# Half-row copies of V on ScalarE, another order at the ends of rows, and a prologue in another order

### Which function is being tuned?

```python
x = L0_attn_x                                # (8, 512, 256), fp32
xn = (x - mean) / sqrt(var + 1e-5)           # over the last axis

# attention: 32 heads, 8 key/value heads, head size 64
q, k, v = xn @ Wq, xn @ Wk, xn @ Wv;  q, k = rope(q, k)
scores = einsum(q, k) / 8, masked to (j <= i) & (i - j < 128)
attn = softmax(scores) @ v @ Wo

# feed-forward: 1024 hidden
h = fwht(xn * SU_ug) / 64
h = silu(h @ W_gate.T * scale_gate) * (h @ W_up.T * scale_up)
ffn = fwht(h * SU_dp) / 64 @ W_down.T * scale_down

out = x + attn + ffn
```

### What does the change do?

1. `value_mix`, two copies of 64 partitions, moves from VectorE to ScalarE and to other places in its queue.
2. The next row's transposed input is made in slots 22 and 24 and no longer both in 22, and ScalarE reads each one in its unit. In the last unit of a row, each fill comes ahead of its transposes.
3. The output of a row is stored in two halves.
4. In the prologue, the signs have a semaphore of their own and are loaded earlier, normalisation comes ahead of the signs, TensorE first multiplies three zero tiles, and the fold of the gate and up weights stands between the projections of k and q.
5. The splits of wq part 1, of wv and of the down weights move behind the first products of row 0.

```diff
@@ -77,7 +77,7 @@
-    WQ_SPLIT_IN_FFN = {1: 2, 3: 3}
+    WQ_SPLIT_IN_FFN = {2: 2, 6: 3}
     WQ_SPLIT_SLOT = {2: 4, 8: 5, 12: 6, 16: 7}
@@ -89,14 +89,14 @@
         found = []
+        if n in (X_SLOT, X_SLOT + 2) and b + 1 < BATCH:
+            found.append(("x", b + 1, 0, (n - X_SLOT) // 2))
         if n in (1, 3):
...
             found.append(("wo", b, *WO_SLOTS[n]))
-        if n == X_SLOT and b + 1 < BATCH:
-            found += [("x", b + 1, 0, c) for c in range(CT)]
         return found
@@ -228,7 +228,9 @@
         had_in = sem("had_in")
+        signs_in = sem("signs_in")
         consts_in = sem("consts_in")
+        warm_in = sem("warm_in")
         wk_in = sem("wk_in")
@@ -309,7 +311,7 @@
-        CONSTS = 5
+        CONSTS = 3
@@ -443,11 +445,13 @@
                     load_wo(b + 1, 1)
-                wait_apart(sp, "sp", wo_added, (b + 1) * 2 * NKV + 2 * NKV)
-                sp.dma_start(out[b, :, :].rearrange("(t p) c -> p t c", p=P),
-                             acc[:, :, :]).then_inc(out_stored, 16)
-
-            sp.wait_ge(out_stored, 16 * (BATCH + 1))
+                for part in range(2):
+                    tiles_of_part = slice(2 * part, 2 * part + 2)
+                    wait_apart(sp, "sp", wo_added, (b + 1) * 2 * NKV + 2 * NKV - 1 + part)
+                    sp.dma_start(out[b, :, :].rearrange("(t p) c -> p t c", p=P)[:, tiles_of_part, :],
+                                 acc[:, tiles_of_part, :]).then_inc(out_stored, 16)
+
+            sp.wait_ge(out_stored, 16 * (2 * BATCH + 1))
@@ -527,7 +531,7 @@
-                wait_apart(pool, "pool", out_stored, b * 16 + 16)
+                wait_apart(pool, "pool", out_stored, 2 * b * 16 + 16)
                 nc.gpsimd.tensor_copy(acc[:, :, :], x_in[:, :, :]).then_inc(acc_init, 1)
@@ -550,10 +554,10 @@
             act.dma_start(had[:, :, :], hadamard.rearrange("s p n -> p s n")).then_inc(had_in, 16)
+            act.dma_start(su_in_sb[:, :], su_in).then_inc(signs_in, 16)
+            act.dma_start(su_mid_sb[:, :], su_mid).then_inc(signs_in, 16)
             act.dma_start(ident[:, :], identity).then_inc(ident_in, 16)
             act.dma_start(scale_gu_sb[:, :], scale_gate_up).then_inc(consts_in, 16)
-            act.dma_start(su_in_sb[:, :], su_in).then_inc(consts_in, 16)
-            act.dma_start(su_mid_sb[:, :], su_mid).then_inc(consts_in, 16)
             act.dma_start(rope_sb[:, 0, :], cos).then_inc(consts_in, 16)
@@ -600,9 +604,11 @@
                 fold_high(n)
-            wq_high(1)
-            act.wait_ge(wv_in, 16)
-            nc.scalar.activation(wv_p[0][:, :, :], kv_stage[:, 1, :, :], ACT.Copy).then_inc(w_hi, 1)
+            act.wait_ge(consts_in, CONSTS * 16)
+
+            def wv_high():
+                act.wait_ge(wv_in, 16)
+                nc.scalar.activation(wv_p[0][:, :, :], kv_stage[:, 1, :, :], ACT.Copy).then_inc(w_hi, 1)
@@ -614,6 +620,13 @@
                     nc.scalar.activation(v_sb[:, i, :], PROJ[:, bank, :], ACT.Copy).then_inc(v_done, 1)
+
+                def value_mix(i):
+
+                    act.wait_ge(v_done, b * TT + i + 1)
+                    HP = P // 2
+                    nc.scalar.activation(v_mix[0:HP, i - 1, :], v_sb[0:HP, i, :], ACT.Copy)
+                    nc.scalar.activation(v_mix[HP:P, i - 1, :], v_sb[HP:P, i - 1, :], ACT.Copy).then_inc(v_mixed, 1)
@@ -654,24 +667,27 @@
                 silu(0)
+                if not b:
+                    wq_high(1)
                 silu(1)
...
                         wd_high(n)
-                for n in range(1, 4):
-                    hidden = HIDDEN_AFTER[n]
-                    for j in hidden:
-                        silu(j)
-                        h_high(j - 1)
-                    if not b and n in WQ_SPLIT_IN_FFN:
-                        wq_high(WQ_SPLIT_IN_FFN[n])
+                for j in range(2, FT):
+                    silu(j)
+                    h_high(j - 1)
+                    if not b and j == 4:
+                        wv_high()
+                    if not b and j in WQ_SPLIT_IN_FFN:
+                        wq_high(WQ_SPLIT_IN_FFN[j])
                 h_high(FT - 1)
...
                 v_copy(1)
+                value_mix(1)
@@ -686,8 +702,9 @@
                         t_copy(2 * u - 2)
-                    if 2 * u == X_SLOT and b + 1 < BATCH:
-                        x_high(b + 1, 0)
+                    for c in range(CT):
+                        if 2 * u == X_SLOT + 2 * c and b + 1 < BATCH:
+                            x_high(b + 1, c)
                     if u < UNITS - 1:
@@ -698,10 +715,12 @@
                     read_values(2 * u + 1)
+                    if not u:
+                        value_mix(2)
                     if u:
                         o_copy(u - 1)
-                    if 2 * u == X_SLOT and b + 1 < BATCH:
-                        x_high(b + 1, 1)
+                    if u == 1:
+                        value_mix(3)
@@ -789,14 +808,15 @@
+            nc.vector.memset(e_sb[:, 0, :, :], 0.0).then_inc(warm_in, 1)
             row_stats(0)
-            dve.wait_ge(consts_in, CONSTS * 16)
+            row_rstd(0)
+            for t in range(TT):
+                row_normalised(0, t)
+            dve.wait_ge(signs_in, 2 * 16)
             nc.vector.tensor_scalar(su_in_sb[:, :], su_in_sb[:, :], float(C) ** -0.5, None, ALU.mult).then_inc(su_done, 1)
             dve.wait_ge(su_done, 2)
-            row_rstd(0)
-            for t in range(TT):
-                row_normalised(0, t)
             dve.wait_ge(w_hi, 1)
@@ -805,17 +825,20 @@
             fold_low(2)
+            fold_low(3)
+            dve.wait_ge(consts_in, CONSTS * 16)
             products(0, "k", 0, 0)
             products(0, "k", 0, 1)
-            fold_low(3)
             fold_low(4)
+            fold_low(5)
             products(0, "q", 0, 0)
             products(0, "q", 0, 1)
-            for n in range(5, CT * 4):
-                fold_low(n)
-            wq_low(1)
-            dve.wait_ge(w_hi, 2)
-            low(wv_p[1][:, :, :], kv_stage[:, 1, :, :], wv_p[0][:, :, :]).then_inc(w_lo, 1)
+            fold_low(6)
+            fold_low(7)
+
+            def wv_low():
+                dve.wait_ge(w_hi, 2)
+                low(wv_p[1][:, :, :], kv_stage[:, 1, :, :], wv_p[0][:, :, :]).then_inc(w_lo, 1)
@@ -876,20 +899,24 @@
                 if not b:
+                    wq_low(1)
                     for n in range(FT // 2):
                         wd_scale(n)
-                    for n in range(FT // 2):
-                        wd_low(n)
-                for n in range(1, 4):
-                    if n in (1, 2):
+                for j in range(2, FT):
+                    n = j // 2
+                    if j in (2, 4):
                         products(b, "q", n, 0)
+                        if not b and j == 2:
+                            wd_low(0)
                         products(b, "q", n, 1)
-                    js = HIDDEN_AFTER[n]
-                    hidden(js[0])
-                    for j in js[1:]:
-                        hidden(j)
-                    if not b and n in WQ_SPLIT_IN_FFN:
-                        wq_low(WQ_SPLIT_IN_FFN[n])
+                    hidden(j)
+                    if not b:
+                        if j in (2, 3, 5):
+                            wd_low(j // 2 + j % 2)
+                        if j == 6:
+                            wv_low()
+                        if j in WQ_SPLIT_IN_FFN:
+                            wq_low(WQ_SPLIT_IN_FFN[j])
                 h_low(FT - 1)
@@ -898,18 +925,9 @@
-                def value_mix(i):
-
-                    dve.wait_ge(v_done, b * TT + i + 1)
-                    HP = P // 2
-                    nc.vector.tensor_copy(v_mix[0:HP, i - 1, :], v_sb[0:HP, i, :])
-                    nc.vector.tensor_copy(v_mix[HP:P, i - 1, :], v_sb[HP:P, i - 1, :]).then_inc(v_mixed, 1)
-
                 for u in range(UNITS):
                         inverse_sum(2 * u - 1)
-                    if u == 2:
-                        value_mix(3)
                     if u >= 2:
@@ -919,8 +937,6 @@
                         fold(2 * u + 1)
-                    if u < 2:
-                        value_mix(u + 1)
                     for n in (2 * u, 2 * u + 1):
@@ -1025,6 +1041,10 @@
+            pe.wait_ge(warm_in, 1)
+            for n in range(3):
+                nc.tensor.matmul(S4[:, 3, :], e_sb[:, 0, 0, :], e_sb[:, 0, :, :].rearrange("p r q -> p (r q)"),
+                                 start=True, stop=True)
             pe.wait_ge(had_in, 16)
@@ -1032,10 +1052,11 @@
             pe.wait_ge(w_lo, 1)
-            for kind in ("k", "q"):
-                for part in range(2):
-                    project(0, kind, 0, part)
+            for part in range(2):
+                project(0, "k", 0, part)
             fold_gate_up(2)
+            for part in range(2):
+                project(0, "q", 0, part)
             fold_gate_up(3)
@@ -1184,12 +1205,13 @@
```

(11 more changed lines are left out.)

### What did one profiled run look like?

One profiled execution on the slowest core, in us unless ns is written; L12 is line 12 of the kernel. 1 busy time (PEld: TensorE's weight loads), 2 busy tenths in 40 slices (PEclk: granted clock), 3 DMA queues, 4 the chain that ended last, 5 costly groups with the idle time before them and its releaser, 6 DMA issues.

```text
span 1320.5 us, 38033 instructions
## 1 busy us (share of the span) xinstructions
PE 1257.2 (95%) x14568; PEld 1063.4 (81%) x14568; DVE 939.3 (71%) x1664; ACT 751.9 (57%) x2814; POOL 647.9 (49%) x655
## 2 busy tenths in 40 slices
PE   7899999999999999999999999999999999999997
PEld 3678888788887888878888788888888888887886
DVE  5668984788648886488854888558874688746875
ACT  3357762577626765267643677346763567625775
POOL 4326652366525654266531665326653366523663
PEclk9999999999999999999999999999999999999999
DMA  6315625144142441424322342323423144141431
GB/s 217 88 52 154 189 83 155 57 126 129 50 144 63 116 130 35 142 80 134 95 89 88 95 134 79 104 73 106 130 90 118 47 117 151 53 142 35 128 97 49
DMA packets 72226, 137.56 MB, mean 104 GB/s; under 512 B 15472, under 2 KB 29296, under 8 KB 72048
## 3 DMA queue, kind: packets, MB, share of 16 engines
q1 hardware_dynamic: 70912, 134.41, 33.6%
q10 hardware_dynamic: 1136, 0.73, 0.2%
HBM read 72.17 MB, written 12.58 MB: 64 GB/s over the span
## 4 chain that ended last, share of the span: by engine, by line
PE 84%; DVE 8%; ACT 6%; issue 2%; DMA 1%; ACTq 0%; DVEq 0%
PE PROJ L948 15%; PE PROJ L950 15%; PE PROJ L949 15%; PE S L1099 10%; PE TR L1113 9%; PE O L1130 5%; PE O L1142 4%; PE TR L1130 4%; ACT e_sb L630 3%; PE S L948 2%; PE S L950 2%; PE S L949 2%; ACT pt_sb L640 1%; DVE S L863 1%; DVE v_mix L906 1%
## 5 line engine op out<-in xcount | busy, mean ns | idle before, releaser
L630 ACT ACTIVATE e_sb<-S,negmax 128x128 f32<-128x128 f32 x1024 | 364.8, 382 | 36.7 <-DVE negmax L865 33.9
L507 POOL TENSOR_TENSOR e_sb<-e_sb,rinv 128x512 f32<-128x512 f32 x256 | 264.8, 1042 | 51.7 <-DVE rinv L870 51.2
L515 POOL TENSOR_SCALAR_AFFINE_SELECT p_cur<-pt_sb 128x512 f32<-128x512 f32 x192 | 122.7, 639 | 275.3 <-ACT pt_sb L640 274.1
L640 ACT ACTIVATE pt_sb<-TR 128x512 f32<-128x512 f32 x256 | 154.8, 605 | 168.0 <-PE TR L1113 168.0
L754 DVE TENSOR_TENSOR prod<-PROJ,rope_sb 128x1024 f32<-128x1024 f32 x160 | 193.2, 1211 | 57.0 <-PE PROJ L950 56.9
L630 ACT ACTIVATION_READ_ACCUMULATOR e_sb<-S,negmax 128x1 f32 x1024 | 225.7, 220 | 0.0
L1113 PE MATMUL TR<-ident,e_sb 128*128 128x128 f32 x1024 | 160.6, 280 | 25.3 <-DVE o_lo L710 15.8
L865 DVE TENSOR_REDUCE negmax<-S 128x4 f32<-128x512 f32 x256 | 177.1, 692 | 8.9
L1099 PE MATMUL S<-k_stack,q_stack 64*64 64x64 f32 (+2 forms) x5632 | 179.8, 266 | 1.7 <-ACT e_sb L630 1.7
L483 POOL TENSOR_TENSOR qy<-prod 128x512 f32<-128x512 f32 x64 | 83.9, 1311 | 177.1 <-DVE prod L754 177.0
L948 PE MATMUL PROJ<-wo_ring,o_hi 128*128 128x256 f32 x512 | 155.0, 303 | 16.0 <-DVE xt_lo L710 14.6
(11 more groups left out here) (102 smaller groups left out, 2856.5 us busy)
## 6 DMA issues: line engine op xcount, KB each, us to landing
q_stack<-qy SPq DMA_DIRECT2D x512, 64.0 KB, 2.0
wq_ring<-wq_split_d SPq DMA_DIRECT2D x56, 512.0 KB, 4.7
wo_ring<-wo_split_d SPq DMA_DIRECT2D x56, 512.0 KB, 3.5
k_stack<-ky SPq DMA_DIRECT2D x256, 64.0 KB, 2.7
x_in<-x SPq DMA_DIRECT2D x8, 512.0 KB, 4.4
wq_split_d<-wq_ring SPq DMA_DIRECT2D x8, 512.0 KB, 3.9
wo_split_d<-wo_ring SPq DMA_DIRECT2D x8, 512.0 KB, 3.4
out<-acc SPq DMA_DIRECT2D x8, 512.0 KB, 4.9
```

What stands on the lines that cost most here:

```text
L507: nc.gpsimd.tensor_tensor(e, e, r, ALU.mult).then_inc(norm_done, 1)
L630: last = nc.scalar.activation(e_sb[:, n % 2, r, :], s_heads(n, 1)[:, r, :], ACT.Exp, bias=negmax[:, n % 2, r:r + 1], accum_out=rowsum[:, n ...
L640: nc.scalar.activation(pt_sb[:, n % 4, :, :], TR[:, :, :], ACT.Copy).then_inc(t_copied, 1)
```

### How fast was the old version?

| | before |
|---|---|
| median of 3 runs | 1325.61 us (1322.61 to 1327.97) |
| profiled execution | 1322.25 us, span 1320.5 us, clock 0.995 |
| PE busy | 1257.2 us (95%) |
| DVE busy | 939.3 us (71%) |
| ACT busy | 751.9 us (57%) |
| POOL busy | 647.9 us (49%) |
| chain that ended last | PE 84%, DVE 8%, ACT 6%, issue 2%, DMA 1% |

### What was predicted before the run?

TensorE was taken to bound the kernel, with some 63 us of waiting to win. Terms of 11 + 10 + 5 + 6 + 1 = 33 us, taken as 30 us off 1325.6, gave 1296 us, range 1286 to 1312.

### What happened to the run time?

The changed kernel takes 1278.91 us (1278.12 to 1279.76, 4 runs); the kernel before took 1326.79 us beside it (1322.61 to 1328.13, 4 runs).

What follows compares the result with a forecast made beforehand.

Steps and rivals of the forecast that it cites:

- TensorE's busy time: Whole kernel: TensorE busy 1257.2 of 1320.5 us; nothing of its own work removed, only some 63 us of waiting can be won.
- The copies on ScalarE: Start of each row: VectorE goes straight on to the attention output's low part; 11 us of the 15.8 us wait won.
- The transposed input: Next row's input, one in each of two units: VectorE's read follows its own transposes; 10 us of 14.6 us won.
- The last unit of a row: A fill now stands between transposes that wait for the copy before them; 5 us of 9.3 us won.
- Prologue and row 0: Signs apart and zeros first bring the first projection forward by 3 us; later splits leave out about 3 us of stalls.
- The stores in halves: Storing a row's output in halves gives 1 us.
- A second discount: On the summed gain: some comes back as other waits, so 30 us is taken instead of 33 us.
- The base: The time before the change, 1325.6 us, from which the summed gain was taken off.
- The prediction's other way: ScalarE's six half copies per row delay exponentials and copies by about 4 us in each of 8 rows: 1328 us.

### Why the time fell further than predicted

The main cause of the gain is that TensorE, which bounds the kernel, stands still for less time: 25.9 us of the profiled span after the change, 63.3 us before (busy for 98% and 95%). That is 37.4 of the 43.1 us by which the profiled execution got shorter, and 5.7 us are less busy time. Three small edits inside every row do most of it. A usual row (from one feed-forward sum to the next) went from 159.0 to 154.6 us. Alone, the copies of V on ScalarE gave 1.6 us a row (14.4 us for the kernel), the transposed input in two slots 1.9 us a row (14.8 us), and the order in the last unit 1.0 us a row (10.9 us, with a wide interval). The row gains add up to 4.5 us against 4.4, so inside rows they do not overlap. The prologue with the later splits and the store in halves gave 12.8 us alone. The four kernel times add up to 52.9 us, where 47.9 us were measured together (1326.8 to 1278.9 us); they are no exact terms, since each also holds how often the clock fell in its runs.

The prediction was 1296 us, with 1286 as its low end; 1278.9 was measured. The direction and the waits that it named were right, and the idle time that it took off for them was right in sum to 1.3 us, in part by luck. It failed in what it left out, TensorE's busy time and clock, in the prologue and in what it took off the sum at the end:

- **TensorE's busy time: a term put at nothing, 7.8 us measured.** The prediction priced waits only. In the seven rows between feed-forward sums, TensorE was busy for 1081.9 us before and 1074.2 us after. About 4.6 us of it are three stretches at half clock in the trace before, behind TensorE's wait for the low part of the output; with the copies on ScalarE none of the seven rows has one, and with the copies put back on VectorE four came back. The other 3 us are 0.3 us per row with the transposed input alone and 0.3 us with the order in the last unit alone; their cause stays open.
- **The copies on ScalarE: 11 us of a wait of 15.8 us forecast, 10.9 us less idle time measured.** The size was right. The reason given, that ScalarE is on the chain there, holds for 1.2 us at another place of the first row; in a later row ScalarE had stood idle for 2.92 us in exactly that place, and two copies take 1.25 us. Another 3.1 us came back through GpSimd, which waited for the transfer out of its rotated queries; the prediction did not have this path. That the two together are near the 4.8 us held back is luck. The kernel took 14.4 us less because the stretches at half clock went too.
- **The transposed input: 10 us of a wait of 14.6 us forecast, 10.6 us less idle time measured.** The wait went whole, and 3.9 us came back as waits for ScalarE's copy of the transposes. The prediction named no such wait and gave no reason for the 4.6 us that it held back, so this nearness is luck too. The kernel took 14.8 us less.
- **The last unit of a row: 5 us of waits of 9.3 us forecast, 4.8 us less idle time measured.** Of the 9.3 us, 6.2 us went; the other 3.1 us are not in last units. The kernel took 10.9 us less, of which some 6 us are seen in its rows.
- **Prologue and row 0: mis-sized, 3 + 3 us forecast, 9.6 us measured.** The first projection came from 18.2 to 15.4 us, close to the 3 us forecast. The stalls of row 0 were put at 3 us without their rows, and 6.8 us were gained there: the waits of TensorE between the first projection and the first feed-forward sum were 3.0 + 2.2 + 0.8 = 6.0 us before, and none of them is left. The stores in halves were put at 1 us; alone with the prologue they gave at most 0.7 us.
- **A second discount: 3 us more held back** for "other waits". What comes back was already taken off each term. All terms behind the first sum were 11 + 10 + 5 + 1 = 27 us, and idle time there fell by 25.7 us in the changed kernel, so 1.3 us and not 3 were missing.
- **The base: 3.4 us missed.** The rows were those of an execution of 1322.25 us, and the sum was taken off a median of 1325.6 us. These 3.4 us are in no wait row. They fit the clock, though this is argued and not shown: in 18 further executions of the kernel before, that at clock 0.998 took 1320.76 us and that at 0.989 took 1329.11 us, while the changed kernel shows 0.999 to 1.000 and stays within 1.6 us.

Together, 7.8 + (9.6 - 6) - 1.3 + 3 + 3.4 = 16.5 us, of the 17 us between 1296 and 1278.9.

The prediction's other way, that ScalarE's new work eats the gain (1328 us), did not happen. What came near that time was the copies left on VectorE behind the output's low part: 1328.9 us, 4.9 us slower than before. There mask and maximum came late, ScalarE waited 2.87 us, TensorE stood 2.3 us for the copied transposes, and in six of eight rows a stretch at half clock followed.

### What carries over to other kernels?

When the bounding engine is 95% busy and its waits are listed, start from each listed wait at full size, and look at the very place where its engine gets work: an average share or a share of the chain doesn't tell. If that row says idle for longer than the new work takes, as here 2.92 against 1.25 us, hold nothing back for that engine there. Some still comes back from whoever is next: here 4.3 of 15.8 us and 3.9 of 14.6 us. Take this off once, not again from the sum. Then look behind each wait for a stretch at a lower clock, and count it as busy time to be won. Moving work behind the urgent instruction in the same queue did not help here, since that queue had no hole; moving it to another engine did.

### What did the runs show of the hardware that was not expected?

A stand-still of TensorE can cost more than its own length. After waits of 1.9 to 2.5 us at the starts of rows, the granted clock was near 0.5, that is 1.2 GHz instead of 2.4, for some 3 to 4 us in 3 of 8 rows of the kernel before, in 4 of 8 of the changed kernel with the copies put back, and in none of the changed one. Over the five traces that have this wait it is 12 of 40 rows; with waits of 2.2 to 2.3 us, in the kernel whose copies stand behind the output's low part, it is 6 of 8. Each such stretch made its row 1.4 to 1.6 us longer. The same wait of 1.9 us in other rows was followed by none, and what decides it is not shown. It also fits the spread from run to run: 8.4 us over 18 executions of the kernel before, 1.6 us over four of the changed one. The Trainium skill, in "TensorE: Matmul & The Clock Gate", section "HAM oscillation — how this bites in real kernels", tells of a kernel whose TensorE falls back to the lower clock after each wait for data and pays for it each time; the trace agrees that a wait comes ahead of the stretch (1.90 us of it, ending at 719.00, clock 0.50 from 720 to 722), but here only some of the waits have that effect.

The same copy of 64 partitions by 512 fp32 elements took 0.39 to 0.43 us on VectorE in 33 of 48 cases and 1.18 to 1.39 us in the other 15, all of which ran wholly beside GpSimd's instructions on two tensors (for `e_sb`, `v_step` and `qy`). In those 15, the copy ended 0.27 to 0.29 us after a GpSimd instruction beside it had ended. Of the pair that held up the output's low part, both are slow in seven rows: 1.19 + 1.39 us, which is 1.7 us more than twice 0.42 us, where TensorE's wait behind it was 1.89 us. No run took GpSimd's work away there, so that it is the cause is not shown beyond these times. On ScalarE the copy took 0.62 to 0.64 us in all 48 cases.
